# A routed mixture-of-experts kernel: transposing the expert blocks' rows with a transposing DMA instead of TensorE

### What does this kernel compute?

```python
x = layernorm(x + attention(x))            # 4096 tokens, D = 256, 16 heads of 16, float32
scores = softmax(x @ Wg.T)                 # 8 experts
val, idx = top_k(scores, 2)
val = val / (val.sum(-1) + 1e-9)
for e in range(8):
    h = x @ W1[e].T + b1[e]                # 256 -> 1024
    a, b = split(h, 2)                     # 512 each
    g = a * sigmoid(b)
    out += (g @ Wo.T + bo) * comb[..., e]  # comb: val at idx, else 0
x = layernorm(x + out)
```

### What was edited?

Per block, SyncE issues one transposing DMA from `xsplit` (128 rows x 512 bf16: the 256 rounded values and their 256 rests) to `xts` (4 chunks of 128 x 128) in place of TensorE's four transposes and ScalarE's copy of 128 x 512. It is issued behind the load of two blocks later. The matmuls and all that follows have a lag of one step more. The ring of loaded rows grows from 6 to 7 buffers, those of split and of transposed rows from 3 to 4. The identity in bf16 is no longer made.

```diff
+        XR, XS = 7, 4
...
-        xsplit = w1_raw[:, 0:768].bitcast(BF16).rearrange("p (b s n) -> p b s n", b=3, s=2)
+        xsplit = w1_raw[:, 0:XS * D].bitcast(BF16).rearrange("p (b n) -> p b n", b=XS)
...
-        xrow = kv[:].rearrange("p b n -> p (b n)")[:, 0:6 * XW].rearrange("p (b n) -> p b n", b=6)
-        xts = xtok[:].rearrange("p b n -> p (b n)")[:, 0:3 * NC * BR].bitcast(BF16).rearrange(
-            "p (b s c n) -> p b s c n", b=3, s=2, c=NC)
+        xrow = kv[:].rearrange("p b n -> p (b n)")[:, 0:XR * XW].rearrange("p (b n) -> p b n", b=XR)
+        xts = xtok[:].rearrange("p b n -> p (b n)").bitcast(BF16).rearrange("p (b k n) -> p b k n", b=XS, k=2 * NC)
...
             def block_slot(m, j, steady):
                 b, jb, live, past = block_of(m, j, 0, steady)
                 if live:
-                    if past(6):
-                        g_out_done(sp, b - 6)
+                    if past(XR):
+                        g_out_done(sp, b - XR)
                     src = sp.value_load(tab_row[0:1, bass.ds(b, 1)], min_val=0, max_val=ROWS - BR)
-                    sp.dma_start(xrow[:, b % 6], routed_x[bass.ds(src, BR)]).then_inc(xrow_in[b % 6], 16)
+                    sp.dma_start(xrow[:, b % XR], routed_x[bass.ds(src, BR)]).then_inc(xrow_in[b % XR], 16)
+
+                b, jb, live, past = block_of(m, j, 2, steady)
+                if live:
+                    sp.wait_ge(x_hi_done, b + 1)
+                    sp.wait_ge(x_lo_done, b + 1)
+                    if past(XS):
+                        sp.wait_ge(hidden_ready, 2 * (b - XS + 1))
+                    sp.dma_start_transpose(xts[:, b % XS], xsplit[:, b % XS]).then_inc(xts_in[b % XS], 16)
...
             def block_slot(m, j, steady):
 
-                def transposes():
-                    b, jb, live, past = block_of(m, j, 2, steady)
-                    if live:
-                        pe.wait_ge(x_hi_done, b + 1)
-                        pe.wait_ge(x_lo_done, b + 1)
-                        if past(1):
-                            pe.wait_ge(xt_copied, b)
-                        for s in range(2):
-                            for c in range(NC):
-                                at = (s * NC + c) * BR
-                                tr = pe.transpose(ps_xt[:, at:at + P], xsplit[:, jb, s, c * P:(c + 1) * P], eye_b[:])
-                        tr.then_inc(xrow_t, 1)
-
-                b, jb, live, past = block_of(m, j, 3, steady)
+                b, jb, live, past = block_of(m, j, 4, steady)
                 if live:
                     e = pe.value_load(tab_expert[0:1, bass.ds(b, 1)], min_val=0, max_val=E - 1)
-                    pe.wait_ge(xt_copied, b + 1)
+                    pe.wait_ge(xts_in[b % XS], 16 * (b // XS + 1))
                     if past(3):
                         pe.wait_ge(g_ready, b - 2)
                     for half in (1, 0):
-                        if half == 0:
-                            transposes()
                         n = 0
                         for w, x in ((w1_hi, 0), (w1_hi, 1), (w1_lo, 0)):
                             for kc in range(NC):
                                 at = kc * 2 * HID + half * HID
-                                mm = pe.matmul(hidden_bank[jb][half][:], xts[:, jb, x, kc],
+                                mm = pe.matmul(hidden_bank[jb][half][:], xts[:, b % XS, x * NC + kc],
                                                w[:, bass.ds(e, 1), at:at + HID].rearrange("p o n -> p (o n)"),
                                                start=(n == 0), stop=(n == 5))
                                 n += 1
                         mm.then_inc(hidden_ready, 1)
-                else:
-                    transposes()
 
             block_slots(pe, block_slot)
...
-                b, jb, live, past = block_of(m, j, 2, steady)
-                if live:
-                    act.wait_ge(xrow_t, b + 1)
-                    if past(3):
-                        act.wait_ge(hidden_ready, 2 * (b - 2))
-                    act.copy(xts[:, jb].rearrange("p s c n -> p (s c n)"), ps_xt[:, 0:2 * NC * BR]).then_inc(xt_copied, 1)
                 b, jb, live, past = block_of(m, j, 1, steady)
                 if live:
-                    act.wait_ge(xrow_in[b % 6], 16 * (b // 6 + 1))
-                    if past(3):
-                        act.wait_ge(xrow_t, b - 2)
-                    act.copy(xsplit[:, jb, 0], xrow[:, b % 6, 0:D]).then_inc(x_hi_done, 1)
-                b, jb, live, past = block_of(m, j, 3, steady)
+                    act.wait_ge(xrow_in[b % XR], 16 * (b // XR + 1))
+                    if past(XS):
+                        act.wait_ge(xts_in[b % XS], 16 * (b // XS))
+                    act.copy(xsplit[:, b % XS, 0:D], xrow[:, b % XR, 0:D]).then_inc(x_hi_done, 1)
+                b, jb, live, past = block_of(m, j, 4, steady)
                 if live:
                     act.wait_ge(gate_biased, b + 1)
...
                     pool.wait_ge(x_hi_done, b + 1)
-                    if past(3):
-                        pool.wait_ge(xrow_t, b - 2)
-                    pool.tensor_tensor(xsplit[:, jb, 1], xrow[:, b % 6, 0:D], xsplit[:, jb, 0], ALU.subtract).then_inc(x_lo_done, 1)
-                    pool.tensor_copy(row_id[:, b % 6:b % 6 + 1], xrow[:, b % 6, D:D + 1]).then_inc(row_id_set, 1)
-
-                b, jb, live, past = block_of(m, j, 4, steady)
+                    if past(XS):
+                        pool.wait_ge(xts_in[b % XS], 16 * (b // XS))
+                    pool.tensor_tensor(xsplit[:, b % XS, D:2 * D], xrow[:, b % XR, 0:D], xsplit[:, b % XS, 0:D], ALU.subtract).then_inc(x_lo_done, 1)
+                    pool.tensor_copy(row_id[:, b % XR:b % XR + 1], xrow[:, b % XR, D:D + 1]).then_inc(row_id_set, 1)
+
+                b, jb, live, past = block_of(m, j, 5, steady)
                 if live:
                     pool.wait_ge(g_ready, b + 1)
...
             def block_slot(m, j, steady):
-                b, jb, live, past = block_of(m, j, 3, steady)
+                b, jb, live, past = block_of(m, j, 4, steady)
                 if live:
                     lin, gate = hidden_bank[jb]
```

More of the change, by code:

```diff
@@ L177, in postln_kernel @@
         pad = sb("pad", [P, D + PADS + 1])
-        row_id = sb("row_id", [P, 6], U32)
+        row_id = sb("row_id", [P, 7], U32)
         CH = HID // P
@@ L183, in postln_kernel @@
         wo_lo = sb("wo_lo", [P, CH, D], BF16)
-        eye_b = sb("eye_b", [P, P], BF16)
         bo = sb("bo", [P, D])
@@ L219, in postln_kernel @@
         ps_lat = ps_t[:, D:D + P]
-        ps_xt = ps_o[:].bitcast(BF16)
         ps_pos = ps_r[:, 0:GT * E].rearrange("p (t e) -> p t e", e=E)
@@ L274, in postln_kernel @@
         b1_in = sem("b1_in")
-        xrow_in = [sem(f"xrow_in{k}") for k in range(6)]
+        xrow_in = [sem(f"xrow_in{k}") for k in range(7)]
+        xts_in = [sem(f"xts_in{k}") for k in range(4)]
         wo_in, wo_hi_done, wo_lo_done = sem("wo_in"), sem("wo_hi_done"), sem("wo_lo_done")
         x_hi_done, x_lo_done = sem("x_hi_done"), sem("x_lo_done")
-        xrow_t, xt_copied, eye_b_set = sem("xrow_t"), sem("xt_copied"), sem("eye_b_set")
         tab_mm = sem("tab_mm")
@@ L356, in block_slots @@
         def block_slots(eng, slot):
-            for m in range(NB // 3 + 2):
+            for m in range(NB // 3 + 3):
                 for j in range(3):
@@ L553, in _ @@
             pe.wait_ge(w1_lo_done, W1C * E)
-            pe.wait_ge(eye_b_set, 1)
             pe.wait_ge(table_step, TAB)
@@ L720, in _ @@
             act.wait_ge(w2_in, 16 * LATE_LOADS)
-            act.copy(eye_b[:], eye[:]).then_inc(eye_b_set, 1)
             act.wait_ge(table_step, TAB)
             def block_slot(m, j, steady):
-                b, jb, live, past = block_of(m, j, 2, steady)
-                if live:
-                    act.wait_ge(xrow_t, b + 1)
-                    if past(3):
-                        act.wait_ge(hidden_ready, 2 * (b - 2))
-                    act.copy(xts[:, jb].rearrange("p s c n -> p (s c n)"), ps_xt[:, 0:2 * NC * BR]).then_inc(xt_copied, 1)
                 b, jb, live, past = block_of(m, j, 1, steady)
                 if live:
-                    act.wait_ge(xrow_in[b % 6], 16 * (b // 6 + 1))
-                    if past(3):
-                        act.wait_ge(xrow_t, b - 2)
-                    act.copy(xsplit[:, jb, 0], xrow[:, b % 6, 0:D]).then_inc(x_hi_done, 1)
-                b, jb, live, past = block_of(m, j, 3, steady)
+                    act.wait_ge(xrow_in[b % XR], 16 * (b // XR + 1))
[3 more added lines that the diff above has]
+                b, jb, live, past = block_of(m, j, 4, steady)
                 if live:
@@ L885, in block_slot @@
                     pool.indirect_dma_start(
-                        routed_g, bass.IndirectOffsetOnAxis(ap=row_id[:, b % 6:b % 6 + 1], axis=0),
+                        routed_g, bass.IndirectOffsetOnAxis(ap=row_id[:, b % XR:b % XR + 1], axis=0),
```

(2 more changed lines are left out.)

### Where does the old version spend its time?

One profiled execution on the slowest core, in us unless ns is written; L12 is line 12 of the kernel. 1 busy time (PEld: TensorE's weight loads), 2 busy tenths in 40 slices (PEclk: granted clock), 3 DMA queues, 4 the chain that ended last, 5 costly groups with the idle time before them and its releaser, 6 DMA issues.

```text
span 733.3 us, 12569 instructions
## 1 busy us (share of the span) xinstructions
PE 636.2 (87%) x3418; PEld 455.6 (62%) x3441; DVE 594.1 (81%) x994; ACT 295.6 (40%) x747; POOL 530.1 (72%) x461
## 2 busy tenths in 40 slices
PE   5899999989998998998976307999999999939894
PEld 3688888878786877786855103444544444518784
DVE  1299999999999999999999534887878887835994
ACT  2224434434343433434323213555555555512564
POOL 3888959898989898989994443666666666637772
PEclk9999999999999999999997657999999999977998
DMA  6311201302212113131101832444444444449962
GB/s 208 80 57 30 82 25 32 116 30 72 73 58 96 49 41 105 39 105 38 36 22 47 306 116 61 150 138 141 137 150 136 146 131 148 135 161 384 360 230 87
DMA packets 48306, 83.57 MB, mean 114 GB/s; under 512 B 6606, under 2 KB 30926, under 8 KB 47215
## 3 DMA queue, kind: packets, MB, share of 16 engines
q1 hardware_dynamic: 33038, 45.71, 20.2%
q0 software_dynamic: 8816, 27.21, 10.3%
q10 hardware_dynamic: 6384, 9.84, 3.8%
HBM read 49.50 MB, written 33.24 MB: 113 GB/s over the span
## 4 chain that ended last, share of the span: by engine, by line
PE 33%; issue 23%; DVE 19%; POOL 18%; DMA 3%; ACT 1%; POOLq 0%; SPq 0%; DVEq 0%; ACTq 0%
DVE ps_o L1053 11%; POOL sprod L827 9%; PE ps_kv L586 4%; PE ps_q L586 4%; PE ps_s L586 4%; PE ps_t L586 4%; PE ps_p L586 4%; PE ps_y L586 4%; PE ps_s L485 3%; POOL w_raw L897 3%; POOL w_lo L841 2%; PE ps_o L570 2%; POOL routed_x L793 2%; DMA routed_x<-x,posi 1%; DMA sprod<-routed_g 1%
## 5 line engine op out<-in xcount | busy, mean ns | idle before, releaser
L485 PE MATMUL ps_s<-sprod,eye 128*128 128x256 f32 x1024 | 233.2, 387 | 18.3 <-POOL sprod L827 16.1
L827 POOL TENSOR_TENSOR sprod<-qt,kv 128x4096 f32<-128x4096 f32 x32 | 229.3, 7167 | 23.1 <-ACT kv L696 19.7
L485 PEld LDWEIGHTS ps_s<-sprod,eye 128*128 128x128 f32 x1024 | 195.7, 193 | 52.1 <-POOL sprod L827 19.7
L1053 DVE TENSOR_REDUCE ps_o<-vprod 128x256 f32<-128x4096 f32 x32 | 141.3, 4416 | 0.0
L998 DVE TENSOR_TENSOR vprod<-ps_p,kv 128x4096 f32<-128x4096 f32 x32 | 141.2, 4413 | 0.0
L875 POOL TENSOR_TENSOR w_raw<-kv,w_raw 128x256 bf16<-128x256 f32 x71 | 46.0, 648 | 72.6 <-ACT w_raw L737 72.5
L793 POOL DMA_INDIRECT routed_x<-x,posi x64 | 64.1, 1002 | 39.9 <-POOL x L805 21.9
L885 POOL DMA_INDIRECT routed_g<-vprod,row_id x71 | 71.3, 1004 | 15.7 <-issue 10.8
L731 ACT COPY xtok<-ps_o 128x512 bf16<-128x512 bf16 x71 | 41.6, 586 | 82.2 <-PE ps_o L570 82.2
L668 ACT COPY ot<-ps_t 128x256 f32<-128x256 f32 x32 | 11.9, 372 | 148.2 <-PE ps_t L504 113.2
L897 POOL TENSOR_TENSOR w_raw<-sprod 128x512 f32<-128x512 f32 x32 | 39.9, 1270 | 7.9 <-DMA sprod<-routed_g 6.7
(11 more groups left out here) (202 smaller groups left out, 1221.2 us busy)
## 6 DMA issues: line engine op xcount, KB each, us to landing
sprod<-routed_g SPq DMA_DIRECT2D x32, 512.0 KB, 7.4
kv<-routed_x SPq DMA_DIRECT2D x71, 129.0 KB, 2.3
w_raw<-in_w_dram SPq DMA_DIRECT2D x8, 1024.0 KB, 5.2
xtok<-in_x_dram SPq DMA_DIRECT2D x32, 128.0 KB, 2.1
sprod<-in_b_dram ACTq DMA_DIRECT2D x8, 512.0 KB, 9.3
out_dram<-vprod ACTq DMA_DIRECT2D x8, 512.0 KB, 4.1
xt<-in_xT_dram SPq DMA_DIRECT2D x31, 128.0 KB, 2.2
routed_x<-pad SPq DMA_DIRECT2D x11, 129.0 KB, 3.7
```

The lines of the kernel that those rows point to most:

```text
L485: mm = pe.matmul(ps_s[:, 0:HG], eye[:], sprod[:, b, k], start=(k == 0), stop=(k == DH - 1))
L827: pool.tensor_tensor(sprod[:, b].rearrange("p d (h g) -> p d h g", h=H), qr, kr, ALU.mult).then_inc(sprod_ready, 1)
L1053: dve.tensor_reduce(osum, vprod[:], AX.X, ALU.add).then_inc(norm_step, 1)
```

### What were the times without the change?

| | before |
|---|---|
| median of 3 runs | 735.62 us (734.55 to 735.69) |
| profiled execution, its own time | 735.14 us |
| its span in the trace | 733.3 us |
| TensorE busy | 636.2 us (87%) |
| VectorE busy | 594.1 us (81%) |
| GpSimd busy | 530.1 us (72%) |
| ScalarE busy | 295.6 us (40%) |
| mean granted TensorE clock | 0.949 |

### What was predicted before the run?

The prediction took TensorE to set the expert stage's pace, before and after the change, at 2.59 us a block after. It summed 735.6 - 15.6 (transposes) + 2 (filling) = 722 us, range 716 to 800.

### Did it help?

Change in run time: +0.6%.

The changed kernel takes 740.12 us (median, 738.46 to 740.52) against 735.62 us before: 1.006 times the time, 95% interval 1.0042 to 1.0078. It is slower by 4.5 us, where 13.6 us less was forecast.

What follows compares the result with a forecast made beforehand.

Steps and rivals of the forecast that it cites:

- The change takes the 0.22 us of transposes off TensorE, 15.6 us: Expert stage, TensorE's chain of about 2.81 us a block: four transposes go, 71 blocks x 0.22 = 15.6 us saved.
- VectorE comes next and fits: Expert stage: VectorE, the next engine, needs 2.3 us a block, under the 2.59 us that TensorE then needs.
- What is added is one transfer, 0.5 us a block of DMA time: Expert stage: one 128 KB transfer a block adds 0.5 us to 1.3 us of DMA time, 1.8 in all, under 2.59.
- A SyncE that needs long to issue: Expert stage, danger on the slow side: SyncE needing several microseconds to issue one transposing DMA would end at 771 us or worse.
- With four buffers it can land late without TensorE waiting: Expert stage: with four buffers the transposing DMA can land a step or more late without TensorE waiting.
- The filling grows by some 2 us: Filling of the pipeline: one transfer in place of transposes and copy adds some 2 us.
- The danger that was priced, pieces of 256 bytes at 64 ns each: Expert stage: 512 pieces make DMA time 3.3 us a block, the limit; 35 us added, 771 us; slower had chance 0.42.

### Why was the prediction wrong?

**The main cause.** The expert stage went from TensorE's pace to that of two other limits that lie almost on top of each other, and both come with the transposing DMA. The first is SyncE's own instruction time. SyncE's turn of one load, one transposing DMA and one read of the block table takes 2.72 us with next to no idle time between, against TensorE's 2.59 us for the matmuls. The second is a closed loop of 3 blocks through the ring of loaded rows: load, cast, split, scatter of the block four earlier, its landing, next load. With the transposing DMAs issued by ScalarE its turn is 8.7 us, 2.90 us a block; without them it is at most 7.9 us, 2.64 us a block. With nine buffers for loaded rows in place of seven, which opens the loop, the kernel took 730.2 us; with the DMA issued by ScalarE, which frees SyncE, 739.2 us; with both 721.1 us, against 740.1 us for the change as it was made and 735.6 us before it. So opening the loop alone gives some 10 us, freeing SyncE alone next to nothing, and both together 19 us. The forecast of 722 us was reached only with both limits out of the way.

**The change takes the 0.22 us of transposes off TensorE, 15.6 us.** Right. With the transposing DMA left out altogether the kernel took 717.7 us and a block 2.60 us, against 2.84 us in the kernel before.

**VectorE comes next and fits.** Right as far as it went: it was busy for 138 of 170 us before and after. The step looked only at engines that have a busy time. SyncE has none on the page, since instructions that issue DMAs and read registers are not counted, and it became the full engine.

**What is added is one transfer, 0.5 us a block of DMA time.** Here the prediction failed: its sum put the instruction that issues the transfer at nothing, and so kept TensorE as the engine that sets the pace. The DMA time was under-sized too, without harm. With the DMA on a queue of its own, 58 transposes took 23.5% of 16 engines for 170 us, 0.69 us of all engines each in place of 0.5. The share of the DMA engines was 0.69, near the 1.8 / 2.59 = 0.70 of the sum, but at 2.92 us a block that is 2.0 us and not 1.8, still under TensorE's 2.59. What was left out is the time of the instruction that issues the DMA: 1.22 us (median), against 0.35 us for a plain load, and the register read behind it took 0.49 us in place of 0.27. Three register reads a block in its place, with no transposing DMA at all, slowed the kernel without transposes from 717.7 to 750.0 us, so such time is enough by itself. A SyncE that needs long to issue was named as a danger, but at several microseconds. With nine buffers of loaded rows, where SyncE waited for no scatter, 2.74 us of its time against TensorE's 2.59 made most of 14 us (730.2 us with the transposing DMA, 716.1 without); some 2 us of them fall before the first block.

The Trainium skill, page "DMA: Bandwidth & Descriptors", section "Issuing engines are not separate DMA queues", says that starting DMAs on several engines saves only the sequencer's time to initiate them, "which is usually small relative to the DMA itself". The traces here differ on the last point: 1.22 us of instruction stand against a landing at 2.8 us from its start.

**With four buffers it can land late without TensorE waiting.** The buffers of split and transposed rows did suffice: with nine buffers of loaded rows and ScalarE as issuer TensorE waited twice for a transposed block, 1.5 us in 170. In the changed kernel it waited 15 times, 15 us in all, for transposing DMAs that were issued late. The step missed the buffers one stage earlier. Six buffers with the scatter three blocks behind the split became seven with four: the difference, 3 blocks a turn, did not grow, while the time of a turn did. Without the transposing DMA SyncE saw a scatter landed 3.1 us after its issue, in the changed kernel after 3.8 us and with ScalarE as issuer after 3.55 us. In the changed kernel SyncE's own instructions lie on the loop as well, since a load stands behind a transposing DMA in its order: it waited only 9.9 of 170 us for scatters, and still the cast waited 45.7 us for loads. With ScalarE as issuer a load landed in 2.68 us on average in place of 2.38, and ScalarE's own instruction stood ahead of the cast; how the rest of the turn divides was not separated.

**The filling grows by some 2 us.** Near: from the last scatter of the first stage to the first matmul 10.21 us against 8.79, 1.4 us more.

**The danger that was priced, pieces of 256 bytes at 64 ns each.** It did not come: with ScalarE as issuer the queue's 32030 packets, of about 240 bytes, took 23.5% of 16 x 170 us, 20 ns each, and the DMA engines' share was 0.69 over that window. The Trainium skill, page "Advanced Engine Details and Errata", section "X-Bar Transpose (TRN2)", calls transposing DMAs on this chip as fast as regular ones. The traces agree only roughly: with ScalarE as issuer 7.73 MB took 23.5% of the engines' time beside 18.2% for 7.80 MB of loads, 1.3 times as much, and in the changed kernel the landing came at 2.8 us beside 2.3.

**The step of lag.** Undoing it wins nothing back: the kernel then took 740.2 us. It loosened the loop (SyncE waited 2.2 us for scatters in 170), and other waits took its place.

### What carries over to other kernels?

When work moves into a DMA, add up the instruction time of the queue that issues it, per step of the loop, as for any other engine: its register reads, its other DMAs and this one, from the queue's timeline, since the page counts none of it as busy. Then count, for each ring of buffers, how many steps pass in one turn (the ring's length less the steps between the first use and what frees the buffer in the program's order) and divide the turn's time by it, because added DMAs can make that turn longer: in their landing times, and in the issuing engine that stands on it. The limits here lay 0.1 to 0.3 us a block above the pace that was hoped for, and that was enough to turn a gain into a loss. Two such limits can hide each other: freeing SyncE was worth next to nothing with seven buffers and 9 us with nine, so test them together as well as alone.

### What was not expected of the hardware?

- The DMA_TRANSPOSE of 128 x 512 bf16 occupies the issuing queue for 1.20 us or more between 470 and 640 us, on SyncE (median 1.22 us) as on ScalarE (1.21 us).
- SyncE's read of one table entry into a register took 0.27 us (median) in the kernel before and 0.49 us in the changed one. In the kernel with three reads more and no transposing DMA the same read took 0.54 us and each of the other three 0.27 us. With the transposing DMA on ScalarE it took 0.27 us again. What makes the difference was not settled.
- One transposing DMA of 128 KB made some 550 packets of about 240 bytes, at 20 ns each, while the loads' packets of about 0.92 KB (8497 packets in 18.2% of the engines' time) took 58 ns each.
